# Transposing packed mask words with a DMA instead of with TensorE and a PSUM extraction, in a two-layer graph attention kernel

## The diff under test

For supertiles 1 to 7 of layer 0, the transposes on TensorE and the extraction on VectorE go away. A DMA transpose, issued from the SyncE queue, reads `packs` and writes `mask_t` in SBUF. The packing is now two VectorE instructions, one for each 16-bit half of the words, so that all low halves of a block lie together; it is done two pairs ahead of use instead of one, and the issue of the loads moves along with it. The byte order of `neg` and `pos` changes to match. The first supertile keeps its TensorE transposes. The store of `x1` shares the SyncE queue with the transposes.

```diff
-        packs = sb("packs", [P, 2, TI, P], U32)
+        packs = sb("packs", [P, 2, TI, 2, P], U16)
...
+        pieces16 = enc[:, :, :, :].bitcast(U16).rearrange("p u t (s c h) -> p u s t h c", s=KP, h=2)
+        turned32 = tb[:, :, :, :].rearrange("p t h i -> p (t h i)").bitcast(U32)
...
+        halves = dict(t=TI, h=2, b=NB // 2)
+        signed = neg[:, :, :].rearrange("p r (t h i b) -> p r t h i b", **halves)
...
         def pair_ahead(layer, q, k):
 
-            if layer == 1 or k % KP or is_last(q) and k == KB - KP or is_first(q) and k < KB - KP:
+            if layer == 1 or k % KP != (1 if is_first(q) else 0):
                 return None
-            return next_pair(q, k // KP)
+            m = k // KP + 2
+            if is_first(q) and m < NU or is_last(q) and m >= NU:
+                return None
+            return (q, m) if m < NU else (q + 1, m - NU)
...
+            def flip(q, m):
+
+                sp.wait_ge(packed, pairs(q, m))
+                apart(sp, q)
+                sp.dma_start_transpose(mask_t[:, q, m, :].bitcast(U16).rearrange("p (g i) -> p g i", i=P),
+                                       packs[:, m % 2, :, :, :].rearrange("p t h c -> p (t h c)")).then_inc(flipped[m % 2], 16)
+
             def body(layer, q):
+                if layer == 0 and not is_first(q):
+                    flip(q, 2)
+                    flip(q, 3)
+                if layer == 0 and not is_last(q):
+                    flip(q + 1, 0)
                 if before(layer, q) is not None:
                     store(*before(layer, q)[0:2])
+                if layer == 0 and not is_last(q):
+                    flip(q + 1, 1)
...
-                loads = {0: (0,), 3: (1,), 5: (2,), 6: (3,)} if layer == 0 and not (is_first(q) or is_last(q)) else {}
+                loads = {0: (1,), 3: (2,), 5: (3,), 6: (0,)} if layer == 0 and not (is_first(q) or is_last(q)) else {}
...
                 if not (is_second(q) and m < 2):
-                    dve.wait_ge(turned, pieces(q, m) - 2)
-                apart(dve, q)
-                nc.vector.scalar_tensor_tensor(packs[:, m % 2, :, :], encw[:, m, :, P:UW], NARROW,
-                                               encw[:, m, :, 0:P], ALU.bitwise_and, ALU.bitwise_or)\
-                    .then_inc(packed, 1)
-
-            def extract(q, m):
-
-                dve.wait_ge(turned, pieces(q, m))
-                apart(dve, q)
-                nc.vector.tensor_scalar(mask_t[:, q, m, :], turned32,
-                                        WORD, None, ALU.bitwise_and).then_inc(masked, 1)
+                    dve.wait_ge(flipped[m % 2], 16 * (flips(q, m) - 1))
+                for h in range(2):
+                    apart(dve, q)
+                    ins = nc.vector.scalar_tensor_tensor(packs[:, m % 2, :, h], pieces16[:, m, 1, :, h], NARROW16,
+                                                         pieces16[:, m, 0, :, h], ALU.bitwise_and, ALU.bitwise_or)
+                ins.then_inc(packed, 1)
...
-                    dve.wait_ge(masked, k + 1 if is_first(q) else pieces(q, m))
+                    if is_first(q):
+                        dve.wait_ge(masked, k + 1)
+                    else:
+                        dve.wait_ge(flipped[m % 2], 16 * flips(q, m))
...
-                    elif k and pair_ahead(layer, q, k - 1):
-                        extract(*pair_ahead(layer, q, k - 1))
...
-            def turn_pair(q, m):
-                pe.wait_ge(packed, pairs(q, m))
-                turn_words(packs16[:, m % 2, :, :], pieces(q, m) - 1)
...
-                        elif pair_ahead(layer, q, k):
-                            turn_pair(*pair_ahead(layer, q, k))
```

More of the change, by code:

```diff
@@ L30 @@
 NARROW = 0xC4C4C4C4
+NARROW16 = 0xC4C4
 BIT = (0x20202020, 0x04040404)
@@ L138, in fast_attention @@
         acc = [ps(f"acc{t}", [P, 512], F32) for t in range(TI)]
-        tb = ps("tb", [P, 2, TI, P], BF16)
+        tb = ps("tb", [P, TI, 2, P], BF16)
         pg = ps("pg", [P, 512], F32)
@@ L178, in fast_attention @@
         turned = sem("turned")
+        flipped = [sem(f"flipped{i}") for i in range(2)]
         masked = sem("masked")
@@ L252, in fast_attention @@
         enc16 = enc[:, :, :, :].bitcast(BF16)
-        packs16 = packs[:, :, :, :].bitcast(BF16)
-        turned32 = tb[:, :, :, :].rearrange("p h t i -> p (h t i)").bitcast(U32)
+        pieces16 = enc[:, :, :, :].bitcast(U16).rearrange("p u t (s c h) -> p u s t h c", s=KP, h=2)
+        turned32 = tb[:, :, :, :].rearrange("p t h i -> p (t h i)").bitcast(U32)
         neg32, pos32 = neg[:, :, :].bitcast(U32), pos[:, :, :].bitcast(U32)
[L256 to L259, removed]
+        halves = dict(t=TI, h=2, b=NB // 2)
+        signed = neg[:, :, :].rearrange("p r (t h i b) -> p r t h i b", **halves)
+        neg8 = neg[:, :, :].bitcast(E5M2).rearrange("p r (t h i b) -> p r t h i b", **halves)
+        pos8 = pos[:, :, :].bitcast(E5M2).rearrange("p r (t h i b) -> p r t h i b", **halves)
         part = scr[:, 0, :].rearrange("p (t s c) -> p t s c", t=TI, s=2)
@@ L315, in pairs, with flips @@
             return NU * (q - 1) + m + 1
[L317 to L323, removed]
+        def flips(q, m):
+            return NU // 2 * (q - 1) + m // 2 + 1
         def pair_ahead(layer, q, k):
-            if layer == 1 or k % KP or is_last(q) and k == KB - KP or is_first(q) and k < KB - KP:
+            if layer == 1 or k % KP != (1 if is_first(q) else 0):
                 return None
-            return next_pair(q, k // KP)
+            m = k // KP + 2
+            if is_first(q) and m < NU or is_last(q) and m >= NU:
+                return None
+            return (q, m) if m < NU else (q + 1, m - NU)
         def mask_at(block):
@@ L563, in _ @@
                     load_adj(1, i // KP)
+            load_adj(2, 0)
             def body(layer, q):
@@ L568, in body @@
                           5: epilogue_end}
-                loads = {0: (0,), 3: (1,), 5: (2,), 6: (3,)} if layer == 0 and not (is_first(q) or is_last(q)) else {}
+                loads = {0: (1,), 3: (2,), 5: (3,), 6: (0,)} if layer == 0 and not (is_first(q) or is_last(q)) else {}
+                if is_last(q + 1):
+                    loads.pop(6, None)
                 groups = {}
@@ L582, in body @@
                         for u in loads.get(k, ()):
-                            load_adj(q + 1, u)
+                            load_adj(q + 1 if u else q + 2, u)
                     for g in groups.get(k, ()):
@@ L727, in compare @@
                     c = NB * k + b
-                    ins = nc.scalar.activation(signed[:, k % SR, b // 2, :, b % 2], srcb[:, q % 2, :], ACT.Sign,
+                    ins = nc.scalar.activation(signed[:, k % SR, :, b // 2, :, b % 2],
+                                               srcb[:, q % 2, :].rearrange("p (t i) -> p t i", t=TI), ACT.Sign,
                                                bias=dcol[:, layer, c:c + 1])
@@ L797, in look @@
             def look(n, made):
-                dve.wait_ge(masked, made)
+                for done in flipped:
+                    dve.wait_ge(done, made)
                 dve.wait_ge(looked, n + 1)
@@ L1134, in body @@
                         if is_second(q) and k == LATE_LOOKS[1]:
-                            look(0, pieces(NQ - 1, NU - 1))
+                            look(0, 16 * flips(NQ - 1, NU - 1))
                         if not (is_second(q) or is_last(q)) and k in LATE_LOOKS:
-                            look(3 * q - 5 + LATE_LOOKS.index(k), pieces(NQ - 1, NU - 1))
+                            look(3 * q - 5 + LATE_LOOKS.index(k), 16 * flips(NQ - 1, NU - 1))
                         if is_last(q) and k == 3:
@@ L1301, in turn_words @@
                     for t in range(TI):
-                        ins = nc.tensor.transpose(tb[:, h, t, :], words[:, t, h:2 * P:2], ident16[:, :])
+                        ins = nc.tensor.transpose(tb[:, t, h, :], words[:, t, h:2 * P:2], ident16[:, :])
                 ins.then_inc(turned, 1)
@@ L1406, in products @@
                             ins = nc.tensor.matmul(
-                                acc[t][:, side * WP:side * WP + WC], m[:, b // 2, t * P:(t + 1) * P, b % 2],
+                                acc[t][:, side * WP:side * WP + WC], m[:, t, b // 2, :, b % 2],
                                 wmov[:, layer, c, side * WP:side * WP + WC], start=first, stop=last, skip_group_check=True)
```

## What the kernel has to compute

```python
def _L0_gnn_ref(h, adj, a):                       # x, adj, a of 2*64
    src, dst = h @ a[:64, 0], h @ a[64:, 0]
    e = src[:, None] + dst[None, :]
    e = jnp.where(e > 0, e, 0.01 * e)
    e = jnp.where(adj > 0, e, NEG_INF)
    return jax.nn.softmax(e, axis=1) @ h

def _L1_gnn_ref(h, adj, W, a):
    Wh = h @ W
    e = leaky_relu((Wh @ a1)[:, None] + (Wh @ a2)[None, :], 0.2)
    scores = jnp.where(adj > 0, e, NEG_INF)
    return elu(jax.nn.softmax(scores, axis=1) @ Wh)

x = _layernorm(x + _L0_gnn_ref(x, adj, a0))
x = _layernorm(x + _L1_gnn_ref(x, adj, W, a1))
```

## The kernel as it stood

| | before |
|---|---|
| median of 3 runs | 414.63 us (414.15 to 415.81) |
| profiled execution, its own time | 414.51 us |
| span in the profile | 412.9 us, mean granted clock 0.984 |
| TensorE matmul / weight load busy | 388.3 us (94%) / 378.8 us (92%) |
| VectorE busy | 361.0 us (87%) |
| ScalarE busy | 330.7 us (80%) |
| GpSimd busy | 268.7 us (65%) |
| adjacency loads (64 issues) | 16.78 MB written, 256 KB each, 11.3 us median from issue to landing |

### Profiler output for the unedited kernel

How to read it: one execution, slowest core, us unless ns; L and a number is a source line. 1 busy time by engine, 2 the same in 40 slices (tenths; PEclk the granted TensorE clock), 3 DMA queues, 4 the chain that set the end, 5 groups by cost and what they waited for, 6 DMA issues and landing times.

```text
span 412.9 us, 11989 instructions
## 1 busy us (share of the span) xinstructions
PE 388.3 (94%) x4530; PEld 378.8 (92%) x4530; DVE 361.0 (87%) x691; ACT 330.7 (80%) x609; POOL 268.7 (65%) x316
## 2 busy tenths in 40 slices
PE   4889999999999999999999999999999999999980
PEld 2788999999999999999998999999999999999970
DVE  3899889987888998988989999799899999899883
ACT  4878994958779697887978799969989797979810
POOL 5744296693968959597681218577767677685731
PEclk9899999999999999999999999999999999999995
DMA  7999949999999999999800000000000000000000
GB/s 135 103 105 105 105 31 102 104 71 98 72 100 103 75 100 79 98 89 95 71 15 2 14 15 2 10 18 2 28 2 27 2 25 0 25 0 27 2 26 17
DMA packets 39166, 21.68 MB, mean 53 GB/s; under 512 B 2128, under 2 KB 39120, under 8 KB 39120
## 3 DMA queue, kind: packets, MB, share of 16 engines
q0 software_dynamic: 33792, 16.78, 51.7%
q1 hardware_dynamic: 4240, 3.25, 2.8%
q10 hardware_dynamic: 1088, 1.05, 0.8%
HBM read 69.31 MB, written 2.10 MB: 173 GB/s over the span
## 4 chain that ended last, share of the span: by engine, by line
PE 52%; DVE 20%; issue 12%; POOL 10%; DMA 2%; ACT 1%; DVEq 0%; POOLq 0%; ACTq 0%
PE acc L1406 49%; DVE neg L957 5%; DVE split L940 3%; DVE pos L969 3%; DMA enc<-in_adj 2%; PE tb L1302 2%; DVE packs L814 1%; ACT neg L728 1%; POOL scr L400 1%; POOL scr L398 1%; POOL scr L419 1%; POOL scr L416 1%; POOL scr L403 1%; DVE scr L985 1%; POOL scr L427 1%
## 5 line engine op out<-in xcount | busy, mean ns | idle before, releaser
L1406 PE MATMUL acc<-wmov,pos 128*128 128x195 bf16 x2000 | 344.2, 248 | 4.8 <-DVE pos L969 3.6
L1406 PE MATMUL acc<-wmov,neg 128*128 128x195 bf16 x2000 | 344.1, 248 | 0.0
L728 ACT ACTIVATE neg<-srcb,dcol 128x512 int8<-128x512 f32 x512 | 300.3, 779 | 0.0
L1406 PEld LDWEIGHTS acc<-wmov,pos 128*128 128x128 fp8e5 x2000 | 196.1, 98 | 9.2 <-DVE pos L969 6.3
L1406 PEld LDWEIGHTS acc<-wmov,neg 128*128 128x128 fp8e5 x2000 | 196.0, 98 | 2.4 <-issue 1.0
L969 DVE SCALAR_TENSOR_TENSOR pos<-mask_t,neg 128x512 uint32<-128x512 uint32 x128 | 102.1, 798 | 13.1
L957 DVE SCALAR_TENSOR_TENSOR neg<-mask_t,neg 128x512 uint32<-128x512 uint32 x128 | 105.3, 822 | 3.9 <-ACT neg L728 2.0
L539 POOL DMA_DIRECT2D enc<-in_adj x64 | 49.0, 769 | 8.8 <-PE tb L1302 4.1
L398 POOL TENSOR_TENSOR scr<-scr,acol 128x260 f32<-128x260 f32 x14 | 13.3, 948 | 57.7 <-issue 43.3
L985 DVE TENSOR_REDUCE scr<-acc 128x130 f32<-128x390 f32 x60 | 32.2, 559 | 5.6 <-PE acc L1406 4.0
L381 POOL TENSOR_TENSOR split<-val,bcol 128x520 f32<-128x520 f32 x15 | 16.5, 1103 | 22.7 <-DVE scr L443 12.1
(11 more groups left out here) (156 smaller groups left out, 344.1 us busy)
## 6 DMA issues: line engine op xcount, KB each, us to landing
enc<-in_adj POOLq DMA_DIRECT2D x64, 256.0 KB, 11.3
x_chunks<-in_x ACTq DMA_DIRECT2D x4, 256.0 KB, 5.4
x_rows<-xout SPq DMA_DIRECT2D x8, 128.0 KB, 5.9
resid<-x_rows SPq DMA_DIRECT2D x8, 128.0 KB, 2.1
out<-xout SPq DMA_DIRECT2D x8, 128.0 KB, 1.7
resid<-in_a SPq DMA_DIRECT2D x1, 64.0 KB, 4.5
ablk<-in_a SPq DMA_DIRECT2D x4, 0.2 KB, 5.5
resid<-in_w SPq DMA_DIRECT2D x2, 16.0 KB, 6.4
```

The costliest lines, as they stand in the source:

```text
L728: ins = nc.scalar.activation(signed[:, k % SR, b // 2, :, b % 2], srcb[:, q % 2, :], ACT.Sign, bias=dcol[:, layer, c:c + 1])
L1406: ins = nc.tensor.matmul(acc[t][:, side * WP:side * WP + WC], m[:, b // 2, t * P:(t + 1) * P, b % 2], wmov[:, layer, c, side * WP:side * W ...
```

## A guess before measuring

TensorE was taken as full in layer 0 (26.00 of 26.00 us), VectorE close behind (23.33 us). From 414.6 us, 6 us, half of 12.6 us of transposes, came off: about 409 us, range 400 to 426 us.

## On the chip

The edit cost 9.7% of the run time.

| | before | after |
|---|---|---|
| median | 415.22 us (4 runs, 414.15 to 417.44) | 457.25 us (4 runs, 452.87 to 460.87) |
| ratio | | 1.0969, 95% interval 1.0862 to 1.1077 |
| one supertile of layer 0: mean of three in the steady part | 24.65 us | 32.6 us |
| one supertile of layer 0: mean of six, from the first partial sums of supertile 1 on | 24.75 us | 31.6 us |
| TensorE busy | 388.3 us | 389.6 us |

The profiled execution after is the longest of its four, 460.87 us, with a span of 459.2 us, and counts as a slow run, which the ratio leaves out: the other three have a median of 455.63 us, so times read from the trace after are some 5 us long over the whole. Layer 1 has the same 21.8 us a supertile in both.

A forecast was written before the change was run, and what follows sets the result against it.

The forecast's parts named there:

- half of their 12.6 us kept: Layer 0, supertiles 1 to 7: of 12.6 us of transposes off TensorE, half gained, the rest lost to VectorE's waits and transfers.
- the strongest way to the other side: Supertiles 1 to 7: transposes holding DMA engines 2 us each, 28 us of transfers, 430 us or more; slower overall 0.37.
- 22.2 us of busy time for VectorE against 22.9 us: One layer 0 supertile: 24.7 us less 1.8 us of transposes takes 22.9 us, of which VectorE needs 22.2 us.
- VectorE's work right as a trade: VectorE, supertiles 1 to 7: extraction's 19.1 us goes, a second packing instruction at 710 ns each adds 19.9 us.
- the 3.1 us wait for TensorE: VectorE's waits for TensorE, 3.1 us, would go: the only thing VectorE gains.
- estimate of 1 to 3 us for packing two pairs ahead at the start: First loads needed earlier, when they run at full rate: a cost of 1 to 3 us.

## Afterwards

### Why the prediction was wrong

**The main cause.** The kernel became 42 us slower, 457.25 against 415.22 us, because VectorE waits for the DMA transpositions: 51.1 us in the profiled execution. A transposition lands 11.8 us after its issue, at the median, while the adjacency loads run, where TensorE's eight transposes took 0.45 us. VectorE can't cover that, for the packing of a pair stands behind the masking of the pair two before it, so that packing, transposition and masking form a loop of 15 to 17 us for half a supertile, where half a supertile took 12.3 us before. With the transposition replaced by a plain DMA copy of the same bytes, and everything else kept, the kernel took 423.12 us. That is 34 of the 42 us.

**The step that failed.** The prediction gave 409 us and a range of 400 to 426 us: TensorE's transposes gone, half of their 12.6 us kept. It had named DMA contention as the strongest way to the other side, with 430 us or more, but gave it as throughput alone: transfers of 28 us a supertile at 2 us for each transposition. The step that failed is the transposition's delay from issue to landing, which the sum put at nothing: it was not compared with the time from packing to use, though the time to landing of the loads stood in the profile (11.3 us at the median). An estimate from these rows would have shown the danger: 11.3 us and VectorE's own packing and masking, 2.2 us (0.71 us for each of two packing instructions, 0.82 us for one masking), are already more than the 12.3 us of half a supertile. What the runs showed in its place is a delay of 11.8 us and 51.1 us of waits for it. The supertile went to 32.6 us in the steady part, not 28 us. A second step, that half of the 12.6 us is kept, failed too (below).

**Delay and throughput, taken apart.** Both are there, and they were told apart by moving one at a time.

- With the packing three pairs ahead, four buffers, the waits for masks fell from 26.2 to 2.7 us in three supertiles and the kernel to 443.55 us. So part of the loss was delay. In the same three supertiles 7.7 us of waits for the adjacency loads came up, with the DMA engines writing 115 GB/s at the mean, 73 GB/s of it the loads'.
- With three pairs ahead and plain copies, which leave the masks untransposed, the time was 432.07 us. The 11.5 us between those two are what the transpositions take from the loads in throughput once their delay is covered.
- With two pairs ahead and every second transposition replaced by a copy, it was still 449.96 us: the pairs that are left make the loop by themselves, and every wait for masks stands before one of them. The waits fell, from 51.1 to 33.9 us, but not to nothing.
- With half the loads left out, the transpositions landed in 4.6 us, and the kernel took 427.20 us. The last transposition, when no load is left, lands in 3.0 us. So some 9 of the 11.8 us are there only beside the loads.

**Why it is so long.** The queue that the transpositions use has 33,808 packets after and 4,240 before, so one transposition is 1,056 packets, 66 for each of 16 DMA engines. A plain copy of the same 256 KB has 144, or 9 each. Beside the loads the packets of the two queues go one for one. Five us inside one transposition of the trace after (86 to 91 us):

```profile
q0 software_dynamic: 784, 0.39, 91.9%
q1 hardware_dynamic: 778, 0.20, 29.8%
```

That is 1,562 packets on 16 engines in 5 us, 51 ns each, so 66 packets with 66 of the loads between them take 6.7 us. The last transposition, alone, had its first packets moving some 1.2 us after its issue and was through them in under 2 us. The rest of the delay lies before the first packet: a transposition issued at 71.66 us stood for over 4 us in which the loads' packets went and next to none of its own (2 against 486 from 72.9 to 75.7 us), and one issued at 77.00 us, while that one was still moving, landed only after 15.7 us. So the delay has three parts: a late start beside the loads, taking turns with them, and, for some, standing behind the transposition before. No run changed the size or number of the packets alone, so that fewer and larger packets would land sooner is supported only by the plain copy, which differs from the transposition in more than that. The Trainium skill, "DMA: Bandwidth & Descriptors", section "Queues, rings and completion order", says that each DMA engine takes turns between its queues packet by packet; the 784 and 778 packets agree with that.

**The rate of the transposition.** The Trainium skill, "DMA: Bandwidth & Descriptors", section "Latency and other measured facts", gives 261 GB/s for a DMA transpose in one kernel; by that, an estimate for 256 KB would be 1.0 us. Here the fastest of 28 took 3.0 us from issue to landing, start included. Its packets took 1.4 us of all 16 engines' time when it ran alone, and 2.6 us each at the mean of the trace after (18.4% of 459.2 us, 84.5 us, on the queue, less 11.6 us of before, by 28). That is slower than the page's figure, and the measurement decides. As a size for throughput the 2 us that the prediction gave its bad case, for a supertile of 28 us, was not far off: with the packing three pairs ahead the steady supertile was 29.5 us.

**TensorE's 12.6 us.** The prediction took these off a full TensorE: 28 groups of transposes of 0.45 us. The groups are gone, but nothing was gained, not even with plain copies, where the masks come in time. In three supertiles of the kernel before (73.95 us) and of the one with plain copies (78.81 us) the windows and VectorE's waits are, first the kernel before:

```profile
122.57:196.52 73.95, 73.43 (x888) 72.19 (x886) 65.96 (x125) 62.09 (x120) 57.25 (x70) 1.00 1.12 92
...
DVE bst L1000 <- POOL scr L443: 2.1, 3, 0.7
DVE neg L957 <- ACT neg L728: 1.3, 3, 0.6
```

and with plain copies:

```profile
126.77:205.58 78.81, 70.55 (x793) 66.26 (x791) 67.73 (x125) 61.89 (x119) 58.25 (x68) 1.00 1.16 125
```

TensorE is busy for 73.43 us before and for 70.55 us with the copies, where it waits for VectorE's masked signs (`pos`) and sums. The chain of waits agrees: in the three supertiles before a third of it (33%) is TensorE's matmuls, and with plain copies no TensorE work is among its twelve largest parts. Before, VectorE is busy for 65.96 us, waits for 4.5 us (0.5 us of it for the transposes) and stands for 3.5 us in the gaps between its instructions. The prediction set 22.2 us of busy time for VectorE against 22.9 us for a supertile without transposes. With the 1.5 us of waits and 1.2 us of gaps a supertile, VectorE fits the 22.9 us only if most of these shrink as well, and the 3.5 us of gaps were still 2.9 us with the copies, while the waits grew. That VectorE's program left no room for the 12.6 us is argued from this and not shown: no run took the transposes off TensorE and left the rest as it was.

**The other 8 us.** With plain copies the kernel is still slower, 423.12 us against 415.22 us, or against the 416.58 us of the kernel before that was run beside it: a ratio of 1.0177, with an interval of 1.0128 to 1.0226, small but clear of 1. The steady supertile is 26.3 us against 24.65 us. In three supertiles VectorE is busy for 1.8 us more and waits 3.7 us more, for GpSimd's epilogue and ScalarE's signs. The prediction had VectorE's work right as a trade: the extraction of 19.1 us against a second packing instruction, 39.0 us for extraction and packing before and 41.0 us for packing after. It had the 3.1 us wait for TensorE as a gain, but other waits took its place. Moving the second packing instruction a step later, with plain copies, where the extraction had stood, shrank those waits as thought, and yet the kernel took 429.06 us, since the copies then start later and VectorE's packing slows from 701 to 818 ns. So the place of the packing moves the waits about, but it doesn't by itself explain the 8 us. How they split between two packing instructions, look ahead, copies and the transposes that TensorE no longer does stays open; the kernel before with only its packing changed was not tried.

**Starting earlier.** The prediction's estimate of 1 to 3 us for packing two pairs ahead at the start fits the plain copies: the first partial sums of the second supertile begin at 49.1 us with them and at 48.0 us before. In the kernel after they begin at 53.5 us, since the first transpositions are waited for. A third pair ahead costs 6 us more than plain copies two pairs ahead.

### What to carry to other kernels

Before work moves from a compute engine to a DMA, write down three numbers: the time from issue to landing of transfers as they are in that stretch of the trace, the time that the program leaves between making the data and using it, and who is made to wait. Here 12 us of delay, and VectorE's own 4 us in the loop, stood against 12.3 us for half a supertile, and the engine that waits is the one that must make the next data. Before counting on work taken off the busiest engine, look at whether the next one has time left once its waits and the gaps between its instructions are counted, not its busy time alone; here 12.6 us were taken off and none came back.

### What the runs showed of the hardware

A DMA transpose of 128 x 1,024 16-bit elements from SBUF to SBUF is 1,056 packets, against 144 for a copy of the same bytes. It landed in 3.0 us with the DMA engines free, 4.6 us beside half the adjacency loads and 11.8 us beside all of them; the copy landed in 2.3 us at best and 5.9 us beside all loads. The stretch 249 to 258 us of the kernel after holds the last transposition by itself, which shows the packet count (share is of 16 engines' 9 us):

```profile
q1 hardware_dynamic: 1056, 0.26, 15.4%
...
mask_t<-packs SPq DMA_TRANSPOSE x1, 3.0
```

Alone it takes 1.4 us of all 16 engines' time (15.4% of 9 us), beside the loads 2.6 us. Its issue occupied the SyncE queue for 1.23 us at the least, that of a copy for 0.49 us. With the transpositions and the packing three pairs ahead the DMA engines' written rate was 115 to 120 GB/s in 27 of 40 slices. With plain copies single slices reach 230 GB/s and more, as a copy writes every byte that it reads, and a load one for four:

```profile
GB/s 131 206 145 103 102 104 141 214 113 102 104 197 128 70 90 84 45 95 249 162 140 217 107 102 103 104 114 232 115 102 102 178 149 62 78 87 43 69 204 188
```

That line is the plain-copy run, 98 to 150 us in 40 slices.
